# Second attention, feed-forward order, 64-column tiles and one-operation ranks in a two-layer vision kernel

**Profile.** How to read it: one execution, slowest core, us unless ns; L and a number is a source line. 1 busy time by engine, 2 the same in 40 slices (tenths; PEclk the granted TensorE clock), 3 DMA queues, 4 the chain that set the end, 5 groups by cost and what they waited for, 6 DMA issues and landing times.

```text
span 67.7 us, 2440 instructions
## 1 busy us (share of the span) xinstructions
PE 52.3 (77%) x1053; PEld 38.0 (56%) x1059; DVE 39.7 (59%) x112; ACT 33.4 (49%) x75; POOL 13.3 (20%) x31
## 2 busy tenths in 40 slices
PE   4999968791878689998339669799879985948850
PEld 1336857591567478967227335695557754517440
DVE  2703998999999958242204601719990086868730
ACT  3401964799945999902020435050028865595400
POOL 5600999300000500000000000000000002399300
PEclk9999999999999999999999999999999999999999
DMA  0989500000000000000000000000000000000011
GB/s 0 240 226 403 233 9 0 0 10 0 0 10 0 0 5 0 10 0 10 0 0 10 0 0 0 0 5 10 0 0 0 0 10 0 10 0 0 0 39 39
DMA packets 1242, 2.16 MB, mean 32 GB/s; under 512 B 144, under 2 KB 720, under 8 KB 1232
## 3 DMA queue, kind: packets, MB, share of 16 engines
q1 hardware_dynamic: 800, 1.48, 6.4%
q10 hardware_dynamic: 432, 0.53, 2.7%
HBM read 1.88 MB, written 0.13 MB: 30 GB/s over the span
## 4 chain that ended last, share of the span: by engine, by line
PE 38%; DVE 20%; ACT 20%; issue 9%; DMA 8%; SPq 1%; DVEq 0%; ACTq 0%
DMA xp<-x_padded 8%; PE psum L489 5%; PE psum L589 5%; PE psum L524 4%; PE psum L612 3%; ACT hat_x L753 3%; DVE taps L936 3%; ACT dist_x L750 3%; ACT xwt L732 2%; DVE qk L881 2%; PE psum L666 2%; DVE xn2t L1068 2%; PE psum L602 2%; PE psum L623 2%; PE psum L536 2%
## 5 line engine op out<-in xcount | busy, mean ns | idle before, releaser
L393 PE MATMUL psum<-idle_bf 128*128 128x512 bf16 (+1 forms) x21 | 7.6, 481 | 1.2 <-POOL idle_bf L335 0.9
L369 POOL TENSOR_TENSOR res<-t,xn2t 128x128 f32<-128x128 f32 x2 | 0.9, 472 | 33.9 <-DVE xn2t L1068 33.9
L1038 DVE TENSOR_REDUCE spread<-psum 128x2 f32<-128x512 f32 x8 | 4.9, 681 | 1.4 <-PE psum L589 1.4
L442 PE MATMUL psum<-qk,xw 128*56 128x64 f32 (+1 forms) x128 | 4.5, 223 | 1.3 <-DVE xw L901 0.7
L424 PE MATMUL psum<-eye,xw 128*120 128x128 f32 x32 | 4.3, 273 | 1.4 <-ACT g L745 1.4
L393 PEld LDWEIGHTS psum<-idle_bf 128*128 128x128 bf16 x27 | 2.8, 115 | 4.3 <-issue 2.8
L442 PEld LDWEIGHTS psum<-qk,xw 128*56 128x56 f32 (+1 forms) x128 | 4.0, 134 | 1.9 <-issue 0.9
L829 ACT ACTIVATE pe<-psum 128x512 f32<-128x512 f32 x8 | 4.3, 594 | 1.5 <-PE psum L612 1.5
L489 PE MATMUL psum<-prblk,taps_t 128*120 128x128 f32 x32 | 4.2, 279 | 0.9 <-ACT prblk L767 0.6
L524 PE MATMUL psum<-wf,xwt 120*32 120x32 f32 x256 | 3.1, 199 | 2.0 <-issue 2.0
L489 PEld LDWEIGHTS psum<-prblk,taps_t 128*120 128x120 f32 x32 | 3.7, 183 | 1.5 <-DVE prblk L977 0.8
(11 more groups left out here) (158 smaller groups left out, 117.2 us busy)
## 6 DMA issues: line engine op xcount, KB each, us to landing
pack_ffn<-pack_ffn_dram SPq DMA_DIRECT2D x1, 609.5 KB, 6.8
pack_l<-pack_l_dram SPq DMA_DIRECT2D x1, 322.0 KB, 5.7
xp<-x_padded SPq DMA_DIRECT2D x1, 288.0 KB, 5.5
pack_l<-pack_l_dram ACTq DMA_DIRECT2D x1, 257.0 KB, 5.4
pack_mid<-pack_mid_dram ACTq DMA_DIRECT2D x1, 135.5 KB, 3.7
x<-x_dram ACTq DMA_DIRECT2D x1, 128.0 KB, 2.3
out_dram<-fin SPq DMA_DIRECT2D x2, 64.0 KB, 1.5
pack_qk<-pack_qk_dram SPq DMA_DIRECT2D x1, 96.0 KB, 2.7
```

The lines of the kernel that those rows point to most:

```text
L393: mm(free[:, 0:width], idle_bf[:, :].to_broadcast([128, 128]), idle_bf[:, :].to_broadcast([128, width]), start=True, stop=True)
L442: last = mm(bank[G_BANK[u]][part, PLACES * BH * m:PLACES * BH * (m + 1)], window(n)[:, part], qk[:, PLACES * n:PLACES * n + PLACES, :, :], ...
L1038: dve.tensor_reduce(spread[:, b, :, h, HD], bank[S1_BANK[b][h]][:, :].rearrange("p (s t) -> p s t", s=2), AX.X, ALU.max).then_inc(max_read ...
```

**Timings so far.**

| what | value |
|---|---|
| median of two runs | 70.31 us |
| the profiled execution's own time | 69.47 us |
| its span in the trace | 67.7 us |
| TensorE matmul busy | 52.3 us, 1053 instructions |
| VectorE busy | 39.7 us |
| ScalarE busy | 33.4 us |
| granted TensorE clock in all 40 slices | 9 tenths or more |
| `averages`: from the first product to the last | 29.37 to 35.10 us |
| first `maxima_turned` | 48.16 to 48.88 us |
| one repeated query product on the chain | 0.63 us |
| eight row maxima | 45.62 to 50.50 us |

**Computes.**

```python
def _L1_attn_ref(x, Wq, bq, Wk, bk, Wv, bv):          # x is layer-normed
    q, k, v = ...                                     # (b, 256, 4 heads, 16)
    scores = einsum('bshd,bthd->bsth', q, k) / sqrt(16)
    weights = softmax(scores, axis=2)
    return einsum('bsth,bthd->bshd', weights, v).reshape(b, s, d)

def _L1_ffn_ref(x, ..., wr, br, w1, b1, w2, b2):      # x is layer-normed
    weights = (einsum('bsd,do->bso', x, wr) + br)[..., 0]
    _, idx = top_k(weights, 128)
    sel_idx = idx[:, :127]                            # ties: the earlier token first
    h = gelu(sel @ w1 + b1)
    y = (h @ w2 + b2) * weights_of_selected
    return zeros.at[sel_idx].set(y) + x

t = t + _L1_attn_ref(_ln_t(t), ...)
t = t + _L1_ffn_ref(_ln_t(t), ...)
```

**Change tried.** Small products that wrote 32 output partitions each (`averages`, `values`) write 64 each, so half as many are issued. The second `second_layer` operand is split the other way, into tiles of 64. In the second attention the repeated query product of image 0 runs before the second image's scores; that of image 1 is gone, and VectorE adds the turned maxima to the queries that it already has. Fillers (`keep_busy`) stand at other places. The first image's normed tokens come from GpSimd. In the feed-forward step both images' hidden products come before the bias products; the rank of both images is one VectorE operation per 128 tokens, with an input of thresholds, in place of comparisons on GpSimd summed on TensorE (image 0) and two VectorE operations (image 1).

```diff
-                   ("earlier", P), ("before", 2 * P)),
+                   ("floor", 2 * P)),
...
+            pool.wait_ge(t2_ready, 1)
+            pool.wait_ge(trstd_ready, 1)
+            for s in range(2):
+                last = pool.tensor_scalar(xn2t[:, s, 0, :], t2[:, s, 0:C], tmv[:, 0, s, 0:1], trstd[:, 0, s:s + 1],
+                                          ALU.subtract, ALU.mult)
+            last.then_inc(xn2t_pool, 1)
...
-            residual(0)
-            pool.wait_ge(wrow_act, 1)
-            pool.tensor_scalar(above[:, 0, 0:HALF], wrow[:, 0:HALF], wcol[:, 0, 0:1], None, ALU.is_lt).then_inc(above_ready, 1)
...
-            pool.tensor_tensor(tied[:, :], equal[:, :], field("ffn", "earlier"), ALU.mult).then_inc(tied_ready, 1)
...
-                    for j, part in enumerate(QUARTERS):
-                        own = slice(HEADS * (j // 2), HEADS * (j // 2) + HEADS)
+                    for j, part in enumerate(HALVES):
+                        own = slice(HEADS * j, HEADS * j + HEADS)
                         last = mm(bank[OX_BANK[u]][part, PLACES * HEADS * m:PLACES * HEADS * (m + 1)], xwt[:, n, part],
                                   wf[:, n, :, own], start=True, stop=True)
...
-                        for j, part in enumerate(QUARTERS):
-                            last = mm(o1_ps[b][part, at:at + HD + 1], pe1[:, HEADS * b + h, tc, 128 * s + 32 * j:128 * s + 32 * j + 32],
+                        for j, part in enumerate(HALVES):
+                            last = mm(o1_ps[b][part, at:at + HD + 1], pe1[:, HEADS * b + h, tc, 128 * s + 64 * j:128 * s + 64 * j + 64],
...
                 for s in range(2):
-                    last = pe.transpose(xn2_ps[b][:, 128 * s:128 * s + 128],
-                                        xn2t[:, s, b, :, :].rearrange("p r c -> p (r c)"), eye[:, :])
+                    for rows in HALVES:
+                        last = mm(xn2_ps[b][rows, 128 * s:128 * s + 128], xn2t[:, s, b, :], eye[:, :], start=True, stop=True)
...
-            scores(1, (0, 1, 2))
+            pe.wait_ge(v1_ready, 1)
+            queries_again()
+            keep_busy(1, bank[3])
             pe.wait_ge(max_ready, 1)
-            scores(1, (3,))
-            pe.wait_ge(v1_ready, 1)
-            queries_again(0)
+            scores(1, range(HEADS))
+            pe.wait_ge(max_ready, 2)
+            keep_busy(3, bank[S1_BANK[0][1]])
             maxima_turned(0)
             pe.wait_ge(max_ready, HEADS + 1)
             keep_busy(1, bank[ST_BANK[0][0]])
             shifted_scores(0)
             pe.wait_ge(max_ready, HEADS + 2)
-            queries_again(1)
+            keep_busy(1, qm_ps[1])
             maxima_turned(1)
...
             values(1, 3)
+            keep_busy(3, bank[2])
             normed(0)
             router_row(0)
+            normed(1)
+            hidden(0)
+            hidden(1)
+            router_row(1)
             second_bias(0)
-            hidden(0)
-            keep_busy(2, bank[2])
-            normed(1)
-            router_row(1)
+            second_bias(1)
             second_layer(0, 0)
             second_layer(0, 1)
-            second_bias(1)
-            hidden(1)
-            ranks()
             second_layer(1, 0)
             second_layer(1, 1)
...
             exponentials(0, 1)
-            queries_with_maxima(1)
             exponentials(0, 2)
...
             exponentials(1, 2)
+            exponentials(1, 3)
             token_rstd(0)
-            exponentials(1, 3)
+            act.wait_ge(ffn_loaded, 16)
+            token_rstd(1)
             act.wait_ge(xn2_done, 1)
             act.activation(xn2[:, 0, :], xn2_ps[0], ACT.Copy).then_inc(xn2_act, 1)
-            act.wait_ge(wrow_done, 1)
-            act.activation(wrow[:, :], wrow_ps[0], ACT.Copy).then_inc(wrow_act, 1)
-            act.wait_ge(ffn_loaded, 16)
-            token_rstd(1)
             act.preload_act_table(ACT.Gelu_apprx_tanh)
...
+            def ranks(b):
+                dve.wait_ge(wrow_done, b + 1)
+                for tc in range(2):
+                    dve.scalar_tensor_tensor(out=counted[:, b, tc, :], in0=wrow_ps[b], scalar=wcol[:, b, tc:tc + 1],
+                                             in1=field("ffn", "floor")[:, P * tc:P * tc + P], op0=ALU.subtract, op1=ALU.is_gt,
+                                             accum_out=rank[:, b, tc:tc + 1]).then_inc(rank_ready, 1)
...
+            dve.tensor_tensor(qm[:, 1, :], qm_ps[1][:, 0:P], qx[:, 1, :], ALU.add).then_inc(qm_dve, 1)
...
             token_stats(0)
-            token_norm(0)
-            router_weights(0)
             tokens(1)
             token_stats(1)
+            router_weights(0)
             token_norm(1)
             router_weights(1)
             dve.wait_ge(xn2_done, 2)
             dve.tensor_copy(xn2[:, 1, :], xn2_ps[1]).then_inc(xn2_dve, 1)
...
+            ranks(0)
+            gates(0)
+            ranks(1)
+            gates(1)
             result(0)
             result(1)
```

More of the change, by code:

```diff
@@ L173, in program @@
         trstd = sb("trstd", [128, B, 2])
-        xn2t = sb("xn2t", [128, 2, B, 2, C])
+        xn2t = sb("xn2t", [128, 2, B, C])
         xn2 = sb("xn2", [128, B, P])
@@ L177, in program @@
         weighted = sb("weighted", [128, B, 2, C + 1])
-        wrow = sb("wrow", [128, P])
         wcol = sb("wcol", [128, B, 2])
[L180 to L185, removed]
+        counted = sb("counted", [128, B, 2, P], BF16)
+        rank = sb("rank", [128, B, 2])
         hid = sb("hid", [128, B, HC, P])
@@ L220, in program @@
         qx_ready, kx_ready, v1_ready, qm_ready = sem("qx_ready"), sem("kx_ready"), sem("v1_ready"), sem("qm_ready")
-        spread_zeroed, s1_done, max_ready, maxt_done = sem("spread_zeroed"), sem("s1_done"), sem("max_ready"), sem("maxt_done")
+        spread_zeroed, s1_done, max_ready, maxt_done, qm_dve = sem("spread_zeroed"), sem("s1_done"), sem("max_ready"), sem("maxt_done"), sem("qm_dve")
         st_done, pe1_ready, o1_done, heads_ready = sem("st_done"), sem("pe1_ready"), sem("o1_done"), sem("heads_ready")
         orec_ready, t2_ready, tstat_ready, tmv_ready = sem("orec_ready"), sem("t2_ready"), sem("tstat_ready"), sem("tmv_ready")
-        tlnv_ready, trstd_ready, xn2t_ready = sem("tlnv_ready"), sem("trstd_ready"), sem("xn2t_ready")
+        tlnv_ready, trstd_ready = sem("tlnv_ready"), sem("trstd_ready")
         xn2_done, xn2_act, xn2_dve, res_ready = sem("xn2_done"), sem("xn2_act"), sem("xn2_dve"), sem("res_ready")
         weighted_ready, bias_ready, wrow_done = sem("weighted_ready"), sem("bias_ready"), sem("wrow_done")
[L227 to L230, removed]
+        wcol_ready, rank_ready, xn2t_pool, xn2t_dve = sem("wcol_ready"), sem("rank_ready"), sem("xn2t_pool"), sem("xn2t_dve")
+        hid_done, hid_ready, y_done = sem("hid_done"), sem("hid_ready"), sem("y_done")
         gate_ready, fin_ready = sem("gate_ready"), sem("fin_ready")
@@ L248, in program @@
         xn2_ps, wrow_ps = (bank[6][:, 0:P], bank[2][:, 0:P]), (bank[7][:, 0:P], bank[4][:, 0:P])
-        hid_ps, y_ps, rank_ps = ((bank[1], bank[3]), (bank[6], bank[7])), (bank[0][:, 0:2 * C], bank[5][:, 0:2 * C]), bank[0][:, 2 * C:2 * C + 2]
+        hid_ps, y_ps = ((bank[1], bank[3]), (bank[6], bank[2])), (bank[0][:, 0:2 * C], bank[5][:, 0:2 * C])
         XW_ON_POOL, XW_ON_ACT, XW_ON_DVE = (5, 6, 7), (1, 3), (0, 2, 4)
@@ L362, in _ @@
             pool.tensor_scalar(xb[:, :], x[:, :], wo_bias[:, :], None, ALU.add).then_inc(xb_ready, 1)
-            def residual(b):
+            pool.wait_ge(t2_ready, 1)
[4 more added lines that the diff above has]
+            last.then_inc(xn2t_pool, 1)
+            for b in range(B):
                 chans = slice(C * b, C * b + C)
                 pool.wait_ge(t2_ready, b + 1)
-                pool.wait_ge(xn2t_ready, b + 1)
-                pool.tensor_tensor(res[:, :, chans], t2[:, :, chans], xn2t[:, :, b, 0, :], ALU.add).then_inc(res_ready, 1)
-            residual(0)
-            pool.wait_ge(ffn_loaded, 16)
-            pool.wait_ge(wcol_ready, 1)
-            pool.wait_ge(wrow_act, 1)
-            pool.tensor_scalar(above[:, 0, 0:HALF], wrow[:, 0:HALF], wcol[:, 0, 0:1], None, ALU.is_lt).then_inc(above_ready, 1)
[L376 to L381, removed]
-            pool.tensor_tensor(tied[:, :], equal[:, :], field("ffn", "earlier"), ALU.mult).then_inc(tied_ready, 1)
-            residual(1)
+                pool.wait_ge(*((xn2t_pool, 1), (xn2t_dve, 1))[b])
+                pool.tensor_tensor(res[:, :, chans], t2[:, :, chans], xn2t[:, :, b, :], ALU.add).then_inc(res_ready, 1)
         @block.tensor
@@ L592, in scores, with queries_again @@
                             last.then_inc(s1_done, 1)
-            def queries_again(b):
-                mm(qm_ps[b][:, 0:P], field("l1", "wq")[HALVES[b], :], xn[HALVES[b], :], start=True, stop=False)
+            def queries_again():
+                mm(qm_ps[0][:, 0:P], field("l1", "wq")[HALVES[0], :], xn[HALVES[0], :], start=True, stop=False)
```

(60 more changed lines are left out.)

**Forecast.** TensorE was to bound the averages and VectorE the end. 1.4 us there and 2.0 us later (0.9 in the attention included) took 3.4 off the 67.7 us span; with 1.8 us added, about 66.3, predicted 66.4, range 65.0 to 68.2.

**Outcome.** Run time went down by 5.2%.

The kernel after takes 66.19 us (median of 11 runs, 65.91 to 68.26) against 70.66 us of the kernel before (median of 10, 69.30 to 72.18). The ratio is 0.948, with a 95% interval of 0.942 to 0.954. The profiled execution took 66.09 us, with a span of 64.3 us, against 69.47 and 67.7 us.

What follows compares the result with a forecast made beforehand.

Steps and rivals of the forecast that it cites:

- The gap in the averages: Averages on TensorE: half as many instructions pass or dissolve the 1.44 us "issue" gap, 1.4 us off.
- The attention: Second attention: first turned maxima start 0.7 us later, yet last exponential ends near 55.9 and last values come 0.9 us earlier.
- The end: From second attention to last result: near 63.7 us where it was near 65.7, 2.0 us off, the attention's 0.9 included.
- The bound: End of the kernel: VectorE bounds it with one copy, four rank operations of 0.47 us, gates and two results.
- the forecast's own counter-case: Starvation moves into the attention, fillers and GpSimd's norm lie on the chain: only 1 us won, 69.3 us; within 2%, chance 0.09.

**Why the prediction was right in its sum and wrong in its parts.**

The forecast of 66.4 us came out at 66.19, and a span shortened by 3.4 us at 3.4. The parts that make the sum were 1.4 us in the averages, 0.9 in the second attention and 1.1 behind it. They came out at 0.75, 1.13 and 1.07, which is 2.95, and 0.44 us of a head start that stood in no part. So the sum owes its fit in part to luck.

**What set the outcome.** The main cause is the order of the work from the second attention's exponentials to the end. ScalarE does all exponentials before any token statistics, VectorE takes up the second image's values before it works on the second norm, the first image's norm went to GpSimd, and both images' hidden products and ranks follow together. With the tiles and the attention's new order, but the old end, and the full clock to the last product, the end came 35.79 us after the first average, against 36.30 us in the kernel before and 33.35 us after the whole change. So 2.44 of the 2.95 us that are won from the averages on appear only with the new end. With one line of that order undone, the first image's statistics ahead of the last exponential, the kernel took 68.52 us in place of 66.19; its trace had 6.83 us at 1.2 GHz, so this is the price of the delay and of the clock together. How the new end's gain divides between VectorE's order, GpSimd's norm, the hidden products and the one-operation ranks isn't shown, since none of them was put back alone.

**The gap in the averages** was to give 1.4 us, since half as many products would get TensorE past a gap of 1.44 us that the profile calls "issue" (it shows nothing that the engine waited for). This step was sized wrongly: it gave 0.75 us (5.68 to 4.93 us). The gap did vanish, but a 64-partition product costs 31 ns where one of 32 costs 11 ns, and the products' own time rose from 3.0 to 4.1 us; a second, shorter gap of 0.31 us went too. With the narrow tiles put back alone the gap was back (1.17 us), and the end was only 0.22 us later from the first average on.

The Trainium skill bears on this in "Runtime: NRT & Kernel Launch", section "Instruction fetch mechanics", which has each engine's instructions come in blocks of 16 KiB, 256 instructions, and the fetch hidden by the rate of issue. The trace agrees with the blocks (0.10 MB in 6 packets after, 0.13 MB in 8 before). On the hiding it doesn't decide: TensorE stood still for 1.44 us behind products that it had issued every 11 ns, with a weight load each, but the instruction queue moved no packet in that gap, the nearest ones at 31.9 and 35.5 us. So a wait for the fetch is likely and not shown; shown is that the gap comes with the narrow products and goes with the wide ones.

**A head start nobody forecast** made up for most of it, and this was luck. The averages of the profiled execution began 0.44 us earlier than before, since the first input load ended sooner (5.08 us on the chain for 5.53). Over the eight traces of this study they began anywhere from 28.41 to 29.94 us, with either input pack, so it isn't the smaller pack. What moves that load stays open: ten of the twelve executions of the kernel after have spans within 0.8 us of each other (64.1 to 64.9 us at clocks of 0.998 or more), which leaves it less room than the 1.5 us between the traces.

**The attention.** The repeated product and the fillers were to delay the first turned maxima by 0.7 us. They delay nothing: the turned maxima start 3.77 us after the first score in the kernel after and 3.74 us in the kernel before. TensorE has to wait there for VectorE's fourth row maximum in both, and the added work fits in that wait. The last values were to come 0.9 us earlier, beside the averages' gain; it was 1.13 us. The reason given, exponentials with no query addition and no statistics between them, held: the eight of them took 6.22 us from the first to the end of the last before (50.60 to 56.82 us) and take 4.96 us after (49.40 to 54.36 us). The starts in the kernel before:

```profile
48.16 0.71 PE L602 MATMUL psum<-eye,spread 128*128 128x128 f32 x4
...
50.60 1.09 ACT L829 ACTIVATE pe<-psum 128x512 f32<-128x512 f32 x2 [1.22 <-PE psum L612]
```

**The end** was to give 1.1 us behind the last values, and gave 1.07 (8.17 to 7.10 us). The size held, and so did one reason: before, the second image's hidden products waited behind the first image's second layer, as the chain of the kernel before shows.

```profile
61.55 1.02 PE psum L666 x8
62.58 0.28 PE psum L661 x2
62.85 0.68 PE psum L647 x4
```

The bound didn't hold. VectorE was named, and the chain of the kernel after runs over GpSimd's norm (1.15 us) and then over 5.02 us of TensorE, up to the last second-layer product at 61.78 us. VectorE's last gate ends 0.42 us ahead of that. That GpSimd's norm might lie on the chain was part of the forecast's own counter-case; it does, and the gain came all the same.

**The clock** stood nowhere in the prediction, and it decides whether the rest is worth anything. The profiled executions of before and after both ran at 2.4 GHz nearly throughout (mean granted clock 1.000 and 0.998), so it is no part of the difference between the two traces. Without the three fillers ahead of the first norm, the kernel after paused TensorE for 1.59 us, ran 3.41 us at 1.2 GHz, and took 68.26 us. With the wide tiles alone the kernel was no faster than before (70.81 against 69.08 us), with a quarter of the profiled execution at 1.2 GHz.

**What stays open.** The medians differ by 4.5 us, the profiled executions by 3.4. The sum took 3.4 us off the span of one execution at the full clock (64.3 us, and 66.1 with the 1.8 us it adds, where it has 66.3), so it forecast such an execution and not the median. Beside the experiments the kernel before ran 14 times more: the seven runs with a clock of 0.975 or more took 69.02 to 69.95 us, the seven with 0.951 or less took 70.14 to 72.67 us. The kernel after took 65.91 to 66.68 us in the ten executions at 0.998 or more, and 66.66 and 68.26 us in the two at 0.974. So the excess over 3.4 us goes with the kernel before being granted the full clock less often; no trace of one of its longer executions shows where it loses it.

**What to carry to other kernels.**

Follow a gain to the engine that must take it up: the last exponentials were earlier by themselves, and nothing came of it until VectorE's list took the second image's values first. In a serial tail, undo the parts one by one at an equal clock, as was done here for some of them only, and look at the granted clock of each trace before any duration is compared. Pauses of TensorE of 0.91 to 1.59 us between dependent products were followed here by 3.4 to 11.4 us at half the clock, and three cheap fillers in such a pause were worth 1.1 and 2.5 us in two pairs of traces. Fewer instructions can remove "issue" gaps in a dense run of tiny products, but price one product of the new shape first: of 1.75 us of gaps 0.75 us were left as a gain here.

**What the runs showed of the hardware.**

- Products that each write 64 output partitions took 31 ns each (96 in 2.95 us), those that write 32 took 11 ns (103 in 1.10 us), with the same 32 moving columns. Four narrow ones cover the same outputs as two wide ones, in 44 ns for 62 ns. The Trainium skill, "TensorE: Matmul & The Clock Gate", section "Why this matters for your kernels", advises to put small outputs into distinct groups of 32 partitions so that products run side by side. The trace agrees as far as the products' own time goes (3.0 us for the 256 narrow ones, 4.1 us for the 128 wide ones); with the gaps that came with the narrow ones the stage was slower by 0.75 us.
- The clock fell to 1.2 GHz behind pauses of TensorE of 0.91, 1.22 and 1.59 us, and once behind one of 0.56 us, and did not fall behind the same 0.56 us in the kernel before, behind one of 0.82 us in the kernel after, nor behind the 1.44 and 0.96 us "issue" gaps of the kernel before. The length of the pause alone doesn't tell.
- At 1.2 GHz 16 values products of the last head took 1.04 us, where 32 took 1.07 us at 2.4 GHz, and the eight products of a norm 1.12 us against 0.66 us at 2.4 GHz.
- GpSimd took 1.14 us for two 128x64 operations for which VectorE needs 0.48 us. They lie on the chain of the kernel after (55.56 to 56.72 us), while VectorE works on the second image's values; whether that exchange pays isn't shown, since it was never put back alone.
